# A two-layer feature-interaction tower on 8 cores: where the first gathers stand, and how chunk 2's pair products are contracted

### Which function is being tuned?

```python
def _cin_layer(x0, xk, W, b):
    out = jnp.einsum('bhd,bmd,shm->bsd', xk, x0, W) + b[None, :, None]
    return jax.nn.relu(out)
x1 = _cin_layer(x0, x0, W1, b1)      # S1 = 128
x2 = _cin_layer(x0, x1, W2, b2)      # S2 = 128
z = jnp.concatenate([x1.sum(axis=-1), x2.sum(axis=-1)], axis=-1)
h = jnp.concatenate([z, dense_ctx], axis=1)
h = jnp.maximum(h @ W_top1 + b_top1, 0.0)
h = jnp.maximum(h @ W_top2 + b_top2, 0.0)
y = h @ W_top3
```

### What was edited?

Before x1's first sum, GpSimd issues chunk 0's gathers and two of chunk 1's, with no waits between them; the rest follow after the sum, nine of them in tile 0. Chunk 2's edges are contracted whole. The turn of chunk 0's x0 on TensorE follows the contraction, and its copy on ScalarE follows the relu. The first slots of the preparation of chunks 1, 2, 3 and 4 move to 14, 12, 8 and 2 (from 10, 10, 6 and 0).

```diff
-WHOLE = 2
+WHOLE = 3
...
-FIRST_PACE = (5, 5, 5, 4, 4, 4, 4, 4, 4, 4)
+AT_ONCE = 2
+FIRST_PACE = (9, 5, 5, 5, 4, 4, 4, 4, 4, 4)
 PACE = 3
...
 def gathered_by(t):
 
-    return min(GATHER0[NQ], GATHER0[2] + sum(FIRST_PACE[:t]) + PACE * max(0, t - len(FIRST_PACE)))
+    return min(GATHER0[NQ], GATHER0[1] + AT_ONCE + sum(FIRST_PACE[:t]) + PACE * max(0, t - len(FIRST_PACE)))
...
-LATE = {0: 10, 1: 10, 2: 6}
+LATE = {0: 14, 1: 12, 2: 8, 3: 2}
...
-            free = GATHERS[1] - GROUPS
-            gather(0, GATHER0[1] + free)
-            for g in range(GROUPS):
-
-                pool.wait_ge(picked, g + 1)
-                gather(GATHER0[1] + free + g, GATHER0[1] + free + g + 1)
+            gather(0, gathered_by(0))
             pool.wait_ge(x1_sum, 1)
...
             for g in range(KEPT):
                 keep_tile(g)
-            keep_x0(0)
             for i in range(EARLY_PIECES, NEXT_PIECES):
                 high_w2(i)
             relu_x1(0)
+            keep_x0(0)
...
-            turn_x0(0)
             pe.wait_ge(w1_sum, 1)
             for e in range(KT):
                 contract(0, e)
+            turn_x0(0)
```

### Where does the old version spend its time?

The page is one execution under the profiler, slowest core; times in us unless marked ns, Lnnn a source line. Parts: engine busy times, 40 slices in busy tenths (PEclk is TensorE's granted clock), DMA queues, the critical chain, the costliest instruction groups (busy, mean ns, idle before and its releaser), DMA issues.

```text
span 331.1 us, 5041 instructions; the slowest of 8 cores (326.2 to 331.1 us)
## 1 busy us (share of the span) xinstructions
PE 311.8 (94%) x1336; PEld 233.6 (71%) x1336; DVE 266.1 (80%) x647; ACT 257.7 (78%) x927; POOL 223.1 (67%) x220
## 2 busy tenths in 40 slices
PE   8959699699999999999999999999999999999976
PEld 3637467578676777776777677777777777887855
DVE  3439977997996897789888898789978987868881
ACT  1329569569888988898889987998889888948841
POOL 6765749877988898997998789855445554413540
PEclk9998999989999999999999999999999999999997
DMA  7714140025006505101500150024000000000000
GB/s 200 234 15 113 29 112 24 6 47 135 5 19 151 190 5 136 47 3 37 146 3 4 26 158 3 3 59 121 0 2 0 2 0 2 0 2 1 1 0 0
DMA packets 12032, 16.86 MB, mean 51 GB/s; under 512 B 2875, under 2 KB 7258, under 8 KB 11876
## 3 DMA queue, kind: packets, MB, share of 16 engines
q1 hardware_dynamic: 9188, 15.88, 16.7%
q0 software_dynamic: 2816, 0.67, 2.6%
HBM read 15.30 MB, written 1.23 MB: 50 GB/s over the span
## 4 chain that ended last, share of the span: by engine, by line
PE 60%; ACT 19%; DVE 14%; issue 5%; another core or an unknown queue 1%; POOL 0%; DVEq 0%; POOLq 0%
PE ps L869 15%; PE ps L873 13%; PE ps L870 13%; ACT ps L559 9%; ACT lanes L559 7%; PE ps L771 7%; DVE lanes L684 5%; PE ps L834 3%; DVE pair L591 3%; DVE lanes L679 3%; DVE pair_low L598 2%; PE ps L816 1%; ACT x1h L491 1%; PE ps L847 1%
## 5 line engine op out<-in xcount | busy, mean ns | idle before, releaser
L559 ACT ACTIVATE ps<-ps,x 128x128 f32<-128x128 f32 x484 | 134.2, 401 | 19.0 <-PE ps L873 17.4
L869 PE MATMUL ps<-w2h,x1h 128*128 128x512 f32 (+1 forms) x320 | 143.2, 448 | 4.1 <-DVE lanes L679 1.7
L873 PE MATMUL ps<-w2h,x1l 128*128 128x512 f32 (+1 forms) x320 | 125.0, 391 | 0.4 <-DVE x1l L622 0.4
L684 DVE SCALAR_TENSOR_TENSOR lanes<-ps,x,lanes 128x128 f32<-128x128 f32 x412 | 115.2, 341 | 12.5 <-PE ps L873 8.3
L870 PE MATMUL ps<-w2l,x1h 128*128 128x512 f32 (+1 forms) x320 | 124.8, 390 | 0.0
L559 ACT ACTIVATE lanes<-ps,x 128x128 f32<-128x128 f32 x352 | 102.7, 426 | 15.0 <-PE ps L873 14.0
L412 POOL DMA_INDIRECT emb<-table,rows x88 | 92.1, 1046 | 26.7 <-issue 14.3
L679 DVE TENSOR_TENSOR lanes<-ps,lanes 128x512 f32<-128x512 f32 x121 | 82.0, 683 | 21.0 <-ACT ps L559 19.5
L442 POOL TENSOR_TENSOR lanes<-lanes 128x512 f32<-128x512 f32 (+2 forms) x93 | 85.8, 923 | 9.4 <-DVE lanes L679 2.5
L432 POOL TENSOR_TENSOR lanes<-lanes 128x512 f32<-128x512 f32 x32 | 44.2, 1382 | 57.6 <-DVE lanes L679 40.5
L869 PEld LDWEIGHTS ps<-w2h,x1h 128*128 128x128 f32 x320 | 60.8, 190 | 29.1 <-issue 10.5
(11 more groups left out here) (54 smaller groups left out, 128.0 us busy)
## 6 DMA issues: line engine op xcount, KB each, us to landing
fac<-fields SPq DMA_DIRECT2D x30, 234.0 KB
fac<-fields SPq DMA_DIRECT2D x10, 175.5 KB
w2x<-w SPq DMA_DIRECT2D x3, 512.0 KB
mlps<-mlp SPq DMA_DIRECT2D x1, 1410.0 KB, 9.1
emb<-table,rows POOLq DMA_INDIRECT x88
fields<-emb SPq DMA_DIRECT2D x18, 53.6 KB
w2x<-w SPq DMA_DIRECT2D x1, 580.5 KB
x0f<-fields SPq DMA_DIRECT2D x6, 78.0 KB
```

Source lines behind the costliest of these rows:

```text
L559: scale = act.activation(to[:, at], bank[:, at], ACT.Copy, scale=x0[:, t, m:m + 1])
L684: fma = dve.scalar_tensor_tensor(out=to[:, at], in0=bank_at(t, n)[:, at], scalar=x0[:, t, m:m + 1], in1=to[:, at], op0=ALU.mult, op1=ALU.add)
L869: pe.matmul(dst, hi, w2h[:, w], start=True, stop=False)
L873: pe.matmul(dst, lo, w2h[:, w], start=False, stop=True).then_inc(bank_full, 1)
```

### How fast was the old version?

| | |
|---|---|
| median of 3 runs | 335.74 us |
| lowest, highest | 332.5, 359.62 us |
| profiled execution, its own time | 332.94 us |
| its span (slowest core) | 331.1 us |
| PE busy | 311.8 us (94%) |
| DVE busy | 266.1 us (80%) |
| ACT busy | 257.7 us (78%) |
| POOL busy | 223.1 us (67%) |
| chain that ended last | PE 60%, ACT 19%, DVE 14%, issue 5% |

### What happened to the run time?

New time over old: 1.0189, so slower.

The changed kernel takes 338.29 us (median of 4 runs, 338.1 to 340.44) against 334.12 us for the kernel before beside it. These medians are 4.2 us (1.2%) apart. In some executions the cores of one die show a lower clock and the time is longer; the ratio leaves those out, which leaves two of the four runs of before (332.48 and 332.5 us), and is 1.0189, with a 95% interval of 1.0119 to 1.0259. So the kernel is slower, by 1.9% on that count; whether by more or less than 2% is open.

The account below looks back on a forecast made before the run. ACT and DVE, emptying TensorE's banks, were taken to pace steady state, and x1's preparation the start. Gains of 1 us at chunk 1 and 2 us at chunk 2, from about 334 us, gave 331.0 us, range 326.5 to 335.5.

Parts of the forecast that it names:

- The waits of 3.3 us ahead of x1's sum come from the gathers and go: Chunk 0's edges: if gathers cause DVE's waits of 0.94 and 2.37 us, x1's first sum comes up to 3.3 us earlier.
- The last gather of chunk 1 ends near 27.5 us, and the fields land 4.4 us later: Chunk 1: six gathers behind the sum, 1.3 us each from near 20 us, end near 27.5 instead of 23.1 us.
- The fields are already a wait: Chunk 1, 36 to 40 us: PE did 1.62 us of work; its contraction waited 2.81 us for a pair.
- Chunk 1 starts 1 us earlier all the same: Chunk 1: with fields late and edges planned later and closer together, it starts 1 us earlier, rather than 3.3 us.
- Chunk 2's whole edges give 2 us: Chunk 2: two casts and two subtractions leave ACT and DVE, worth about 2 us, for two slightly longer contractions.
- Past chunk 2 nothing changes: After chunk 2: nothing changes except where two or three gathers lie.
- The strongest way to the other side: Start: the 3.3 us waits stay, chunk 1's fields come 4.4 us later, only chunk 2's 2 us return: 340 us; slower 0.05.

Follow-up runs that it names:

- all eight first: The changed kernel with all eight of chunk 1's gathers issued before x1's sum, no wait between them, then the pace of before: 336.12 us.

### Why was the prediction wrong?

It forecast 331.0 us, a gain of 3 us; measured were 338.29 us against 334.12 us, a loss of 4.2 us by the medians.

The main cause of the loss is that six of chunk 1's eight gathers stand behind x1's first sum, so that chunk 1's fields come 6.7 us later (their store starts at 31.18 instead of 24.45 us on the slowest core) and PE, DVE and ACT have nothing left to do from 36 to 40 us. With the gathers of before put back in the changed kernel it took 334.32 us, level with the 334.18 us of the kernel before. With the changed gathers alone in the kernel before it took 338.81 us. With the kernel before untouched but for the store of chunk 1's fields, held so that it started 4.5 us later on core 0, the kernel took 341.47 us against 335.07 us, and core 0's span rose by 4 us in the runs measured side by side.

Step by step:

- *The waits of 3.3 us ahead of x1's sum come from the gathers and go.* They went: the first relu is at 18.88 to 19.59 us on all cores. But the prediction read them on one core, the slowest. Only three of the eight had them, at 23.11 to 25.48 us against 19.16 to 19.97 us on the others.
- *The last gather of chunk 1 ends near 27.5 us, and the fields land 4.4 us later.* Undersized. It ended at 29.56 us: one gather first waited 0.97 us for a bank, and two took 1.81 and 1.87 us beside VectorE's subtractions, where 1.3 us a gather with its gap had been reckoned. With 2.60 us from the last gather's start to its landing, the store came 6.7 us later.
- *The fields are already a wait, as TensorE waited 2.81 us for a product and did 1.62 us of work in 36 to 40 us.* A misreading. On that core the fields had landed: chunk 1's first product ran at 34.45 us without a wait. TensorE's wait was for a later product, which took 2.08 us instead of 0.55 us beside GpSimd's work. Four of the other cores did wait for the fields, 0.84 to 2.49 us. That the fields matter was right, but this row did not show it.
- *Chunk 1 starts 1 us earlier all the same.* This is the step that failed, and it turned the sign. An earlier x1 of chunk 0 only makes tiles 0 and 1 run out earlier; it does not bring chunk 1's fields. The two effects were netted as if they lay on one path, while chunk 1 starts at the later of the two. The first product came at 39.6 instead of 33.3 us (medians of the cores). Its x1 came 3.8 us later (46.2 to 50.0 us, medians of the cores), and after the hole the contraction ran at a granted clock of 0.50.
- *Chunk 2's whole edges give 2 us.* Right. Alone they gave 1.8 us (332.43 against 334.18 us), and in the changed kernel chunk 1 to chunk 2 took 27.3 us instead of 29.2.
- *Past chunk 2 nothing changes.* Wrong by 3.1 us: x1 of chunk 3 comes 5.0 us late instead of 1.9. It goes with an overlap of two instructions, shown in the last section: on six of the eight cores chunk 3's first subtraction takes 1.85 to 2.48 us instead of 0.68 us beside a GpSimd addition, and PE waits 1.91 to 2.58 us for it. On five of the six PE's granted clock then is 0.59 to 0.71 in 94 to 98 us. From chunk 2 to chunk 3 the two cores without the overlap take 27.6 and 27.7 us, as before (27.5 us); the one with the overlap and the full clock takes 29.2 us; the five with both take 30.6 to 30.9 us. It takes late fields and later slots together: the later slots with early fields do not do it (chunk 3 at 100.8 us), nor do late fields with the earlier slots, where no addition met the subtraction on seven cores and the distance was 27.9 to 28.5 us.
- *The strongest way to the other side,* 340 us with the 3.3 us staying, had the right size through half of the right mechanism: late fields, but with the stall gone.

The later edge slots are not the main cause: set back to the earlier ones in the changed kernel, the time was 339.86 us, not less, as what this won at chunk 3 was lost at chunk 1 (51.5 us instead of 50.0) and chunk 4. With early fields they do seem to cost: the changed kernel with the old gathers is 1.9 us over the kernel before with whole edges alone, a difference that it shares with the later turn of x0.

### What carries over to other kernels?

When work moves from before an event to behind it, follow the longest chain of dependent transfers that starts in that work to its first reader (here gather, store, shifted load, product: 11.8 us from the last gather's start to the first product), and ask what the engines have to do until then. A gain on a neighbouring path cannot be set against that lateness: the stage starts at the maximum of the two, not at their sum. And look at a stall on all cores before pricing it from the page of the slowest one. A wait for a product can be a slow product and not late data: look at how long the product itself took.

### What did the runs show of the hardware?

**Where a VectorE subtraction and a GpSimd addition overlap, one of them takes long.** After, core 5, then core 6, timeline (start us, us, engine, line, operation):

```profile
91.55 1.85 DVE L594 TENSOR_TENSOR pair_low<-pair,pair_high 117x512 fp32r<-117x512 f32 x1
...
91.58 1.27 POOL L433 TENSOR_TENSOR lanes<-lanes 128x512 f32<-128x512 f32 x1
...
93.55 0.73 PE L762 MATMUL ps<-pair_high,w1h 117*128 117x512 f32 x1 [1.91 <-DVE pair_low L594]
```

```profile
90.67 0.68 DVE L594 TENSOR_TENSOR pair_low<-pair,pair_high 117x512 fp32r<-117x512 f32 x1
...
91.33 1.78 POOL L433 TENSOR_TENSOR lanes<-lanes 128x512 f32<-128x512 f32 x1
...
91.50 0.47 PE L762 MATMUL ps<-pair_high,w1h 117*128 117x512 f32 x1 [0.71 <-DVE pair_low L594]
```

On core 5 DVE's takes 1.85 us, about its usual 0.68 plus POOL's 1.27, and PE waits 1.91 us instead of 0.71. On core 6 it is POOL's that takes long (1.78 us). The order of the starts does not tell which: on core 4 the subtraction starts 0.65 us ahead of the addition and takes 2.48 us (over the end of a gather too), and on core 0 of the kernel before it starts 0.10 us behind and keeps its 0.68 us, as the addition is the long one:

```profile
85.38 1.92 POOL L432 TENSOR_TENSOR lanes<-lanes 128x512 f32<-128x512 f32 x1
...
85.48 0.68 DVE L598 TENSOR_TENSOR pair_low<-pair,pair_high 117x512 fp32r<-117x512 f32 x1
```

The 2.04 us of pair_low in the chain of the kernel before is chunk 2's first subtraction, and the whole edges of the change take it out. The Trainium skill, GPSIMD Engine Reference, section Key points, says that GpSimd shares its SBUF interfaces with VectorE, with contention for VectorE instructions that have two SBUF inputs; this trace agrees. The gathers of 1.81 and 1.87 us beside VectorE's subtractions on W2 fit it too, but not every gather there is slow: on core 4 of the kernel before, one at 26.90 us, inside the same three subtractions, took 1.11 us.

**Gathers in flight ahead of x1's sum go with a stall on two or three cores.** It stood in the profiled executions of all five kernels that had them there (before, gathers put back, chunk 2 whole, store held, all eight first), on cores 4, 5 and 7 or on 0, 1 and 3, with x1's first relu at 23 to 26 us instead of 19 to 21. In the three profiled executions without such gathers, 24 cores in all, none had it; the one late core among them waited 4.44 us for a gather's landing, which the profile names. GpSimd itself can stand in the stall: on core 4 of the kernel before it was idle for 1.65 us ahead of its gather at 22.09 us. The profile names no releaser, and what stalls is open.

**A gather lands well after its issue has ended.** The issue of chunk 1's last gather takes 1.00 us; its landing is awaited for 2.60 us from the same start. The Trainium skill, DMA: Bandwidth & Descriptors, section Anatomy of one DMA — SWDGE (gpsimd) path, puts the fixed part of such a transfer at about 2.0 us. The 2.60 us here, which include the issue, are 0.6 us above that.
